# Weighting gathered rows on VectorE instead of ScalarE in a four headed graph attention pass

**Trace summary.** The page is one execution under the profiler, slowest core; times in us unless marked ns, Lnnn a source line. Parts: engine busy times, 40 slices in busy tenths (PEclk is TensorE's granted clock), DMA queues, the critical chain, the costliest instruction groups (busy, mean ns, idle before and its releaser), DMA issues. The chain is left out here.

```text
span 5778.4 us, 66082 instructions
## 1 busy us (share of the span) xinstructions
PE 3140.8 (54%) x12602; PEld 2327.5 (40%) x12602; DVE 2783.6 (48%) x7236; ACT 1061.2 (18%) x2798; POOL 2532.2 (44%) x2802
## 2 busy tenths in 40 slices
PE   1000034334666666289998336666666646666656
PEld 0000023332355455256665124444444435555643
DVE  7500044444566666456664654444444464454432
ACT  0000000000000000034443014444444420000001
POOL 0777737772444444056663033333333216555500
PEclk9999965555566666568886557777777775555555
DMA  5520012221322222322222043333333202111100
GB/s 128 24 22 14 13 56 51 51 51 17 90 70 70 68 68 63 8 59 55 57 55 28 6 132 89 90 88 89 89 89 89 59 3 55 37 37 37 37 7 11
DMA packets 331955, 312.61 MB, mean 54 GB/s; under 512 B 206983, under 2 KB 263986, under 8 KB 331602
## 3 DMA queue, kind: packets, MB, share of 16 engines
q0 software_dynamic: 105696, 257.41, 18.2%
q1 hardware_dynamic: 196082, 51.76, 5.5%
q10 hardware_dynamic: 29952, 0.87, 0.3%
HBM read 271.85 MB, written 37.98 MB: 54 GB/s over the span
## 5 line engine op out<-in xcount | busy, mean ns | idle before, releaser
L740 POOL DMA_INDIRECT l3a_gat<-t_z,src_i x416 | 396.8, 954 | 873.9 <-PE l3a_ps_a L891 669.7
L891 PE MATMUL l3a_ps_a<-l3a_gat,l3a_hot 128*128 128x258 f32 x1664 | 596.6, 522 | 182.1 <-ACT l3a_gat L1736 169.3
L740 POOL DMA_INDIRECT l1a_gat<-t_k,src_i x416 | 396.4, 953 | 446.7 <-DVE l1a_made L1411 289.9
L740 POOL DMA_INDIRECT l3b_gat<-t_zo,src_i x416 | 414.0, 995 | 354.0 <-PE l3b_ps_a L884 192.4
L757 DVE TENSOR_TENSOR l_acc<-l_acc,l3a_ps_a 128x516 f32 x416 | 287.8, 692 | 566.5 <-PE l3a_ps_a L891 561.8
L891 PEld LDWEIGHTS l3a_ps_a<-l3a_gat,l3a_hot 128*128 128x128 f32 x1664 | 424.4, 268 | 331.6 <-ACT l3a_gat L1736 200.6
L667 POOL DMA_INDIRECT l2e_gat<-t_h,l2e_idx x416 | 414.8, 997 | 200.7 <-issue 109.3
L1736 ACT ACTIVATE l3a_gat<-l3a_gat,l3a_s 128x128 f32<-128x128 f32 x1664 | 496.9, 389 | 0.0
L213 POOL DMA_INDIRECT rec_s<-scat_s_out,scat_s_idx x390 | 401.5, 1030 | 133.5 <-issue 109.8
L667 POOL DMA_INDIRECT l0e_gat<-t_hr,l0e_idx x416 | 396.4, 953 | 112.7 <-issue 70.4
L1107 PE MATMUL l0e_ps<-l0e_gat,l0e_hot 128*128 128x128 f32 x832 | 213.7, 438 | 351.9 <-DMA l0e_gat<-t_hr,l0e_idx 346.2
(11 more groups left out here) (478 smaller groups left out, 6503.1 us busy)
## 6 DMA issues: line engine op xcount, KB each, us to landing
rec_s<-fill_st SPq DMA_DIRECT2D x26, 288.0 KB
l2f_rec<-rec_s SPq DMA_DIRECT2D x104, 72.0 KB
l0e_gat<-t_hr,l0e_idx POOLq DMA_INDIRECT x416
l1a_gat<-t_k,src_i POOLq DMA_INDIRECT x416, 2.8
l2e_gat<-t_h,l2e_idx POOLq DMA_INDIRECT x416
l3a_gat<-t_z,src_i POOLq DMA_INDIRECT x416, 3.7
l3b_gat<-t_zo,src_i POOLq DMA_INDIRECT x416, 2.6
t_z<-l_acc SPq DMA_DIRECT2D x1, 6450.0 KB, 18.9
```

The source lines that it names most:

```text
L740: pool.indirect_dma_start(out=gat[:, n % ring, u, :], out_offset=None, in_=table, in_offset=bass.IndirectOffsetOnAxis(ap=src_i[:, n * G + ...
L891: ins = pe.matmul(ps_a[:, u % 2 * 2 + h, 0:ws // 2], lhsT=hot[:, n % 10, u, :], rhs=src[:, h * ws // 2:(h + 1) * ws // 2], start=True, sto ...
```

**Old kernel.**

| | us |
|---|---|
| median of 3 runs | 5769.87 |
| the profiled execution's own time | 5780.24 |
| span of the profiled execution | 5778.4 |
| first gather to last matmul start of the four headed pass | 3391.4 to 4647.7 |
| in 3442 to 4642: PE / DVE / ACT / POOL busy | 811.42 / 507.27 / 560.88 / 358.04 |
| in 3442 to 4642: granted PE clock | 0.77 |
| step with the backward carry (k = 1): end of DVE's last scan, start of the sums' matmuls | 4004.62, 4007.97 |
| DVE's one-hot operation starts, the next DVE operation starts (k = 3) | 4025.60, 4026.21 |

**Reference program.**

```python
def gat_layer(h, fc_W, attn_W, edge_w, m_w, src, dst, pd):
    z = lrelu(h @ fc_W.T)
    a = (z @ attn_W[0, :d])[src] + (z @ attn_W[0, d:])[dst]
    ne = lrelu(a * pd[:, 0] * edge_w[0, 0]) * m_w[0, 0]
    ex = jnp.exp(ne - segment_max(ne, dst)[dst])
    alpha = ex / segment_sum(ex, dst)[dst]
    return segment_sum(alpha[:, None] * z[src], dst)
heads = [gat_layer(h, fc_W[i], ...) for i in range(4)]
x = lrelu(concatenate(heads, axis=1))
...
```

**Patch.** DVE takes over the weighting of the rows in the four headed pass: one copy of the exponentials per quad and one multiplication of 128 x 512 per tile, in place, in place of one copy and sixteen activations of 128 x 128 per quad on ACT. `attend` calls the new function through its `weigh_dve` argument, so that DVE does a quad's weighting in the step where ACT did it, after the one-hot operation, the scans and the settling of that step, and signals once per quad; PE's `add_up` waits once per quad for it, where it waited once per tile.

```diff
-            def weigh_rows(act, rows, u, e):
-                if u == 0:
-                    act.copy(rows[:, :, H3 * D:Z3], e.rearrange("p h g -> p g h"))
-                for h in range(H3):
-                    z = rows[:, u, h * D:(h + 1) * D]
-                    ins = act.activation(z, z, ACT.Copy, scale=e[:, h, u:u + 1])
+            def weigh_rows(dve, link, rows, made, e):
+                dve.tensor_copy(rows[:, :, H3 * D:Z3], e.rearrange("p h g -> p g h"))
+                for u in range(G):
+                    z = rows[:, u, 0:H3 * D].rearrange("p (h d) -> p h d", h=H3)
+                    ins = dve.tensor_tensor(z, z, e[:, :, u:u + 1].to_broadcast([P, H3, D]), ALU.mult)
                 return ins
...
             attend("l3a", H3, 1.0, t_z, Z3, 10, a_dst, H3, gat_score(H3, H3 * D),
-                   gat_settle(H3, coef[:, 0:4], coef[:, 4:8]), acc[:], Z3, None, weigh_rows, True, rescale)
+                   gat_settle(H3, coef[:, 0:4], coef[:, 4:8]), acc[:], Z3, weigh_rows, None, True, rescale)
```

**Forecast.** A loop between PE and DVE was taken to bound the four headed pass; losing 1.7 us per chunk, 44 us over 26 chunks, plus about 16 us in the drain, the forecast was 5830 us, range 5785 to 5885 us.

**Effect.** Run time went up by 0.66%.

The kernel became slower: 5809.95 us (median of 4 runs, 5808.36 to 5812.47) against 5771.16 us for the kernel before, a ratio of 1.0066 with a 95% interval of 1.0048 to 1.0083. The forecast was 5830 us.

The account below looks back on a forecast made before the run.

Parts of the forecast that it names:

- The loop between PE and DVE: Four headed pass: DVE's additions and one-hot, PE's turn, ACT's copy and weighting, then matmuls bound its about 1200 us.
- The price of the weighting: Copy and four multiplications on DVE: 2.65 to 2.95 us per quad before PE may start its matmuls.
- The term for the settling step: At k = 3, matmuls had begun 1.76 us after the settling's last operation; a loss of about 1.05 us per chunk.
- The term for the step with the rescaling (k = 2): Matmuls had begun 2.68 us after the one-hot's end; the step loses about 0.1 us.
- The term for the step with the first scans (k = 0): Matmuls had begun 1.72 us after the last scan; the step loses about 1.05 us.
- The gain in the step with the backward carry (k = 1): Matmuls had begun 3.35 us after the scan; the step gains about 0.55 us.
- The drain: Last six quads: ACT no longer runs ahead, each pays most of 2.8 us, about 16 us more.
- The strongest way to the other side: Matmuls free of ACT run 0.7 us per quad faster, giving back 73 us, about 5755 us; chance of faster 0.13.

**Why the forecast of a slower kernel was right, and where its sum was off.**

The main cause: the weighting moved from ACT, which could run beside PE and DVE, into DVE's program order, and PE had to wait for all four tiles of a quad there. In two places the weighting came to stand in front of the matmuls behind other work of DVE. In the drain, the end of the pass, DVE can weight a quad only after it has added the quad before, where ACT had run ahead: the stretch from the last one-hot to the last addition grew from 72.05 to 93.1 us, and with the weighting of the last six quads alone given back to ACT it took 76.2 us and the kernel 5784.36 us instead of 5809.95. In the step of each chunk in which the scores are settled, the weighting waits for the settling: the period, from one one-hot to the next, grew from 11.73 to 12.78 us, and with the settling moved behind the weighting the full steps, all steps ahead of the drain, took 1113.1 us instead of 1129.1 (1113.4 before) and the kernel 5790.32 us. So each edit undoes most or all of the loss in its own stretch, and in the traces 13.7 and 14.2 of the 34.2 us by which the whole pass had grown; they were not run together. The single signal is a condition of the loss: with the weighting still on DVE but a signal after each tile the kernel took 5773.73 us, level with the kernel before.

**The loop between PE and DVE sets the time of the pass: right.** ACT lost 496 us of busy time and the kernel still became slower. PE had waited 169.3 us for ACT's weights in the pass and then waited 193.0 us for DVE's.

**The price of the weighting, 2.65 to 2.95 us per quad: just under its lower end.** From the start of the copy to the end of the fourth multiplication a quad took 2.54 to 2.64 us in the trace, 2.58 us in the mean, since the four multiplications followed each other every 0.61 us. The page "VectorE: DVE Perf Modes" of the Trainium skill, in its section on the TRN2 errata, gives (N + 151) / 0.96 ns for an fp32 addition of two tensors, 691 ns at 512 columns. The trace agrees for one multiplication, with a mean of 684 ns.

**The term for the settling step, 1.05 us per chunk: right.** Its period grew by 1.05 us and moving the settling took 1.02 us back.

**The term for the step with the rescaling (k = 2), a loss of 0.1 us: right.** Without the first of these steps, in which the pass still fills, its period grew from 10.40 to 10.56 us.

**The term for the step with the first scans (k = 0), 1.05 us: too large.** The matmuls did start 0.81 us later, but the period grew by only 0.48 us, because the time from the first matmul to the end of the last addition fell from 6.89 to 6.50 us. Why these came closer together was not tried.

**The gain in the step with the backward carry (k = 1), 0.55 us: half of what it was.** The period fell by 1.07 us. The forecast read the gap from one step, 3.35 us; its mean was 3.76 us. There ACT's chain had started only after PE's transposes, while DVE's weighting runs under them, and PE finds the rows ready. These two terms are why the full steps cost 15.7 us and not 44; both were off to the same side.

**The drain, 16 us for the last six quads: right.** With those six quads given back to ACT the drain became 16.9 us shorter in the trace. The whole stretch grew by 21.05 us because it holds three more quads, which the forecast had counted among the full steps.

**The strongest way to the other side, matmuls that run 0.7 us per quad faster without ACT beside them: did not happen.** From the first matmul to the end of the last addition the mean was 6.72 to 6.73 us in both kernels.

**Not seen: what finer signals would do.** With a signal after each tile the kernel took 5773.73 us, level with the kernel before (ratio 1.0003, 0.9993 to 1.0013). Against the changed kernel the matmuls started 1.3 us earlier on average, but the quad then took 0.94 us longer, since PE soon had to wait for additions that stood behind the weighting on DVE. If that wait alone had mattered, and DVE's order not at all, about 5665 us was expected; that fell. On ACT, where a quad takes 4.78 us, one signal per quad in place of four costs 332 us.

**What to carry to other kernels.**

Work on an idle engine that runs beside the bottleneck's loop costs little more than its first piece, if that engine signals piece by piece; before moving it into the queue of an engine of that loop, look in each kind of step at what will stand in front of it and what will come to stand behind it, and read the gap as a mean over many steps and not from one. Look at the drain of a pipeline by itself: a separate engine can run ahead there, one that also does the additions cannot. A finer signal can undo such a loss, as it did here; it gains more only as far as the same engine isn't also what frees the consumer's buffers.

**What the runs showed of the hardware that was not expected.**

Some of POOL's gather issues grew when DVE weighted rows beside them, from a usual 0.95 us to 2.74 us at most, and POOL's busy time for the 416 gathers rose from 396.8 to 445.7 us. The timeline of the changed kernel at k = 1 and at k = 2:

```profile
4002.05 2.66 POOL L740 DMA_INDIRECT l3a_gat<-t_z,src_i  x1 [0.30 <-issue]
...
4013.25 0.95 POOL L740 DMA_INDIRECT l3a_gat<-t_z,src_i  x1 [0.30 <-issue]
```

The first started 0.64 us after the start of the four multiplications and ended 0.82 us after their end; the second started 1.21 us after the start of its four and was not held at all. Of 166 issues that overlapped a weighting, 46 took over 1.3 us, 23 of them 2.66 to 2.74 us, and all of those 23 started 0.56 to 0.64 us after the multiplications did. The Trainium skill's page "SBUF — State Buffer" says, in its section on the two separate sides, that a DVE operation with two SBUF inputs and a GpSimd operation that reads SBUF take a shared port pair as a lock, and that the one that comes second blocks fully. The 23 longest, which ended only after the multiplications, can be read so; the 120 that overlapped and took at most 1.17 us cannot, without more being known of when such an issue reads SBUF, and no run here shows that. Nothing shows that it cost time: no DVE wait in the pass ended with a gather's landing.

The granted clock of PE was lower after the change: 0.74 in the full steps (from 0.77) and 0.74 in the drain (from 0.83), so a larger share of the time at the lower of its two levels, 1.2 and 2.4 GHz; in the drain PE had been idle for 0.9 to 5.1 us ahead of each quad's matmuls. In the full steps the clock doesn't set the loss: with a signal after each tile they ran at 0.71 and took 1112.4 us, no longer than before. In the drain it costs something: two quads of the changed kernel, sixteen matmuls each, with PE idle for 3.69 us ahead of both (us, busy of PE, weight load, DVE, ACT and POOL, granted clock):

```profile
4652.11:4656.29 4.18, 4.09 (x16) 2.79 (x16) 2.08 (x3) 0.00 (x0) 0.00 (x0) 1.00 0.00 0
...
4669.04:4675.35 6.31, 6.30 (x16) 4.78 (x16) 2.08 (x3) 0.00 (x0) 0.00 (x0) 0.59 0.00 0
```

What part of the drain's loss came by way of the clock was not separated.
